# The first attention layer ordered by pairs of heads with both batches together, and loads held back until needed

## The edit

TensorE's order in the first layer becomes, for each pair: scores of both batches, values of both batches (of the pair before), q, k, turn of the first unit, v of both batches, turn of the second unit. Before, the shape of the tile changes four times in each unit; now it changes three times in each pair. For this the turned probabilities `pt`, and the place in `ps_t` that values are summed in, have two buffers by unit, and `v0` has three; k of a pair goes to the other bank. ScalarE, VectorE and GpSimd follow: ScalarE splits the second unit's exponentials around the k copy and a copy of turned tiles. The last units are ordered by pair too, so the first batch's sum is finished after the turns of the last pair. The third weight part of pair 0 and the weights of pair 1 wait for the first part, those of pair 2 wait for those of pair 1, and the masks, the rows, `wo0` and the weights of later layers are issued behind the first layer's, one set for each pair. Splits of a call into its two halves elsewhere leave the instructions the same.

```diff
-UNITS0 = [(m, b) for m in range(PAIRS - 2) for b in range(B)] + [(m, b) for b in range(B) for m in (PAIRS - 2, PAIRS - 1)]
+UNITS0 = [(m, b) for m in range(PAIRS) for b in range(B)]
+V_SLOTS = 3
...
-    + [(use, bank) for m in range(2, PAIRS) for use, bank in ((f"q0_{m}", 0), (f"v0_{m}_0", 1), (f"k0_{m}", 0), (f"v0_{m}_1", 1))]
+    + [(use, bank) for m in range(2, PAIRS) for use, bank in ((f"q0_{m}", 0), (f"k0_{m}", 1), (f"v0_{m}_0", 0), (f"v0_{m}_1", 1))]
...
-        pt = sb("pt", [P, 2, 512])
+        pt = sb("pt", [P, 2, 2, 512])
...
             load_first(1)
             sp.dma_start(col[:], cols).then_inc(col_loaded, 16)
+
+            sp.wait_ge(w_first_loaded[0], 16)
+            load_first(2)
             load_w(1)
-            load_first(2)
             sp.dma_start(ident[:], ident_in).then_inc(ident_loaded, 16)
+
+            sp.wait_ge(w_loaded[1], 16)
             load_w(2)
...
+            later = {3: [(wo0, wo0_t, wo0_loaded)], 4: [(row, rows.broadcast_to([P, N_ROWS]), row_loaded)],
+                     5: [(a1_w, wa1, wa1_loaded)], 6: [(a2_w, wa2, wa2_loaded)], 7: [(a3_w, wa3, wa3_loaded)]}
             for m in range(RAW, PAIRS):
 
                 bank, before = USES[f"v0_{m - RAW}_{B - 1}"]
                 sp.wait_ge(w_ready[bank], before + 1)
                 load_w(m)
-                if later and m % 2 == 1:
-                    dst, src, loaded = later.pop(0)
+
+                sp.wait_ge(w_loaded[m % RAW], 16 * (m // RAW + (m % RAW > 0)))
+                for dst, src, loaded in later[m]:
                     sp.dma_start(dst[:], src).then_inc(loaded, 16)
...
# TensorE, the loop
-            for n in range(TAIL):
-                m, b = UNITS0[n]
-                turn0(n)
-                if n == 0:
-                    piece0_v(1, 0)
-                    piece0_v(1, 1)
-                    scores0(n + 2)
-                elif n < TAIL - 1:
-                    scores0(n + 2)
-                piece0("qk"[b], m + 2)
-                values0(n)
-                piece0_v(m + 2, b)
...
+            for m in range(1, PAIRS - 2):
+
+                scores0(2 * m + 2)
+                scores0(2 * m + 3)
+                values0(2 * m)
+                values0(2 * m + 1)
+                piece0("q", m + 2)
+                piece0("k", m + 2)
+                turn0(2 * m + 2)
+                for b in range(B):
+                    piece0_v(m + 2, b)
+                turn0(2 * m + 3)
+
+            scores0(TAIL + 2)
+            scores0(TAIL + 3)
+            values0(TAIL)
+            values0(TAIL + 1)
...
+            out0(0, PAIRS - 1, 0)
+            turn0(TAIL + 2)
+            out0(0, 2, 1)
+            turn0(TAIL + 3)
+            values0(TAIL + 2)
...
+            values0(TAIL + 3)
+            out0(2, 3, 1)
+            out0(PAIRS - 1, PAIRS, 0)
+            out0(3, PAIRS, 1)
             k1(0)
             q1(0)
-            turn0(TAIL + 3)
-            out0(3, PAIRS - 1, 1)
             scores(1, 0, 0)
             v1(0)
-            values0(TAIL + 3)
             scores(1, 0, 1)
...
# VectorE, the loop
+            for m in range(1, PAIRS - 2):
+                row_max0(2 * m + 2)
+                row_max0(2 * m + 3)
+                recip(2 * m + 2, 4)
+                copy_q0(m + 2)
+                copy_k0(m + 2)
+                copy_pt(2 * m + 2)
+                copy_v0(m + 2, 0)
+                recip(2 * m + 3, 4)
+                copy_v0(m + 2, 1)
+                copy_pt(2 * m + 3)
...
# ScalarE, the loop
-            for n in range(TAIL):
-                m, b = UNITS0[n]
-                copy_pt(n)
-                (copy_q0, copy_k0)[b](m + 2)
-                copy_o0(n)
-                if n < TAIL - 1:
-                    exps0(n + 2)
-                if b == 0 and m + 3 < PAIRS:
-                    round_w(m + 3)
...
+            for m in range(1, PAIRS - 2):
+                if m + 3 < PAIRS:
+                    round_w(m + 3)
+                exps0(2 * m + 2)
+                copy_o0(2 * m)
+                copy_o0(2 * m + 1)
+                copy_q0(m + 2)
+                exps0(2 * m + 3, (0, 1))
+                copy_k0(m + 2)
+                copy_pt(2 * m + 2)
+                exps0(2 * m + 3, (2, 3))
+                copy_pt(2 * m + 3)
...
# GpSimd, the loop
+            for m in range(1, PAIRS - 2):
+                split_w(m + 2)
+                normalize(2 * m + 2)
+                normalize(2 * m + 3)
```

More of the change, by code:

```diff
@@ L399, in copied, with stay_awake @@
                 pe.wait_ge(w_copied[bank], before + 1)
+            def stay_awake(columns):
+                pe.matmul(ps_s[:, 0, 0, 0:columns], zeros[:, 0:P], zeros[:, 0:columns], start=True, stop=True)
             def piece0(what, m):
@@ L414, in piece0 @@
                         if m == 0 and t % 3 == 0:
+                            if s == 1 and c == 0 and what == "q":
+                                stay_awake(LEN)
                             pe.wait_ge(z_split, s + 1)
@@ L506, in _ @@
             for _ in range(3):
-                pe.matmul(ps_s[:, 0, 0, :], zeros[:, 0:P], zeros, start=True, stop=True)
+                stay_awake(B * LEN)
             piece0("q", 0)
@@ L515, in _ @@
             piece0("k", 1)
+            for b in range(B):
+                piece0_v(1, b)
             pe.wait_ge(ident_loaded, 16)
-            for n in range(TAIL):
-                m, b = UNITS0[n]
-                turn0(n)
-                if n == 0:
-                    piece0_v(1, 0)
-                    piece0_v(1, 1)
-                    scores0(n + 2)
-                elif n < TAIL - 1:
-                    scores0(n + 2)
-                piece0("qk"[b], m + 2)
-                values0(n)
-                piece0_v(m + 2, b)
-            scores0(TAIL + 1)
+            turn0(0)
+            scores0(2)
+            piece0("q", 2)
+            turn0(1)
+            scores0(3)
+            values0(0)
+            values0(1)
+            piece0("k", 2)
+            turn0(2)
+            for b in range(B):
+                piece0_v(2, b)
+            turn0(3)
+            for m in range(1, PAIRS - 2):
[6 more added lines that the diff above has]
+                turn0(2 * m + 2)
+                for b in range(B):
+                    piece0_v(m + 2, b)
[4 more added lines that the diff above has]
+            values0(TAIL + 1)
             pe.wait_ge(row_loaded, 16)
             pe.wait_ge(wo0_loaded, 16)
-            turn0(TAIL)
-            scores0(TAIL + 2)
             start_sum(0)
[L538 to L543, removed]
-            start_sum(1)
-            out0(PAIRS - 2, PAIRS, 0)
+            start_sum(1)
+            out0(0, PAIRS - 1, 0)
[3 more added lines that the diff above has]
+            values0(TAIL + 2)
             def scores(layer, b, u, halves=(0, 1)):
@@ L617, in values1 @@
                         for p in range(2):
-                            turned = pt[:, jt, (p * 2 + e) * P:(p * 2 + e + 1) * P]
+                            turned = pt[:, n % 2, jt, (p * 2 + e) * P:(p * 2 + e + 1) * P]
                             row_o, row_sum = (part * 2 + p) * 32, ((1 - part) * 2 + p) * 32
@@ L748, in values3 @@
                     for half in range(2):
-                        turned = pt[:, half, p * P:(p + 1) * P]
+                        turned = pt[:, n % 2, half, p * P:(p + 1) * P]
                         row_o, row_sum = (g % 2) * 64 + half * 32, (1 - g % 2) * 64 + half * 32
@@ L799, in _ @@
             scores(1, 0, 3)
-            turn(1, 0, 2)
+            turn(1, 0, 2, (0,))
+            turn(1, 0, 2, (1,))
             scores(1, 1, 0)
             values(1, 0, 2)
-            turn(1, 0, 3)
+            turn(1, 0, 3, (0,))
+            turn(1, 0, 3, (1,))
             v1(1)
@@ L809, in _ @@
             scores(1, 1, 2, (0,))
-            turn(1, 1, 0)
+            turn(1, 1, 0, (0,))
+            turn(1, 1, 0, (1,))
             out_product(1, 0)
@@ L814, in _ @@
             scores(1, 1, 2, (1,))
-            turn(1, 1, 1)
+            turn(1, 1, 1, (0,))
+            turn(1, 1, 1, (1,))
             scores(1, 1, 3)
@@ L825, in _ @@
             values(1, 1, 2)
-            turn(1, 1, 3)
+            turn(1, 1, 3, (0,))
+            turn(1, 1, 3, (1,))
             inner(1, 0, 1)
@@ L843, in _ @@
             scores(2, 0, 1)
-            turn(2, 0, 0)
+            turn(2, 0, 0, (0,))
+            turn(2, 0, 0, (1,))
             values_in3()
@@ L847, in _ @@
             l2in(1)
-            turn(2, 0, 1)
+            turn(2, 0, 1, (0,))
+            turn(2, 0, 1, (1,))
             q2(1)
@@ L854, in _ @@
             scores(2, 1, 1)
-            turn(2, 1, 0)
+            turn(2, 1, 0, (0,))
+            turn(2, 1, 0, (1,))
             turn_norm(2, 0)
@@ L859, in _ @@
             inner(2, 0, 0)
-            turn(2, 1, 1)
+            turn(2, 1, 1, (0,))
+            turn(2, 1, 1, (1,))
             inner(2, 0, 1)
@@ L876, in _ @@
             scores(3, 0, 1, (1,))
-            turn(3, 0, 0)
```

(145 more changed lines are left out.)

123 lines of the change are left out of this document (69 added, 54 removed).

## The computation

```
# layer 0, for each of 16 batch elements (2 a core)
h = concat over the two halves c of the 256 positions of Wqkv[c] @ z[..., half c] + Winj[c] @ ctx[..., half c]
q, k, v = split(h)                                  # 16 heads of 64
score = einsum('bndi,bndj->bnij', q + r_w_bias, k) / sqrt(64)
prob  = softmax(score, axis=-1)
attn  = einsum('bnij,bndj->bndi', prob, v)
x     = Wo @ attn + bo + z
x     = (x - mean(x)) / sqrt(var(x) + 1e-5)
# layers 1 to 3: attention over keys of ctx (and of x), mlp with gelu (1, 2), norms
```

## Baseline

| | |
|---|---|
| time, median of 3 | 255.65 us (255.53 to 256.04) |
| time of the profiled execution | 256.72 us |
| its span, slowest core | 254.9 us |
| TensorE busy | 232.1 us, 91% |
| VectorE, ScalarE, GpSimd busy | 63%, 58%, 33% |
| chain that ended last | TensorE 75%, VectorE 15%, ScalarE 4%, DMA 3% |
| TensorE's longest wait in the first 125 us | 3.0 us, for the low part of z |
| second half of z, issue to landing | 6.89 us, landed at 8.61 us |
| step from one q/k projection matmul to the next | 0.12 us |

### Profiler output for the unedited kernel

One profiled execution on the slowest core, in us unless ns is written; L12 is line 12 of the kernel. 1 busy time (PEld: TensorE's weight loads), 2 busy tenths in 40 slices (PEclk: granted clock), 3 DMA queues, 4 the chain that ended last, 5 costly groups with the idle time before them and its releaser, 6 DMA issues.

```text
span 254.9 us, 5358 instructions; the slowest of 8 cores (252.5 to 254.9 us)
## 1 busy us (share of the span) xinstructions
PE 232.1 (91%) x2122; PEld 188.8 (74%) x2122; DVE 160.2 (63%) x308; ACT 148.4 (58%) x412; POOL 84.2 (33%) x76
## 2 busy tenths in 40 slices
PE   7599999999999999899999999999989999787661
PEld 2498888878888788797878788787749788655550
DVE  2238566455666453357998961837793449999943
ACT  3248476576766645326755686036659159989910
POOL 6044274744637414420300228676020301000101
PEclk9679999999999999999999999999999999999995
DMA  5999519406200000000993000000000000000000
GB/s 129 286 360 324 156 17 254 129 16 171 90 0 3 0 4 0 3 0 0 269 278 118 1 3 3 0 0 3 0 1 3 0 3 0 4 0 3 0 23 21
DMA packets 4696, 17.02 MB, mean 67 GB/s; under 512 B 704, under 2 KB 2496, under 8 KB 4032
## 3 DMA queue, kind: packets, MB, share of 16 engines
q1 hardware_dynamic: 4672, 16.68, 22.0%
HBM read 16.42 MB, written 0.26 MB: 65 GB/s over the span
## 4 chain that ended last, share of the span: by engine, by line
PE 75%; DVE 15%; ACT 4%; DMA 3%; issue 2%; SPq 0%; POOLq 0%; ACTq 0%; POOL 0%; DVEq 0%
PE ps_w L416 11%; PE ps_t L477 6%; PE ps_w L428 6%; PE ps_s L607 6%; PE ps_s L445 6%; PE ps_t L467 6%; PE ps_t L568 4%; DVE probs L1083 4%; PE ps_w L660 4%; DVE negmax L1091 3%; PE ps_w L669 3%; PE ps_s L622 3%; PE ps_s L669 3%; DMA z_raw<-ctx_dram 3%; PE ps_w L499 3%; DVE sums_inv L1098 2%
## 5 line engine op out<-in xcount | busy, mean ns | idle before, releaser
L1535 ACT ACTIVATE probs<-probs,negmax 128x128 f32<-128x128 f32 (+1 forms) x128 | 44.0, 418 | 15.4 <-DVE negmax L1091 15.1
L1702 POOL TENSOR_TENSOR probs<-probs,rsum 128x1024 f32<-128x1024 f32 (+1 forms) x16 | 29.4, 1840 | 40.2 <-DVE rsum L954 39.5
L1484 ACT ACTIVATE probs<-ps_s,negmax 128x256 f32<-128x256 f32 x64 | 29.6, 480 | 2.1 <-DVE negmax L959 1.8
L1542 ACT COPY pt<-ps_t 128x512 f32<-128x512 f32 x40 | 21.6, 582 | 13.9 <-PE ps_t L568 13.6
L1098 DVE RECIPROCAL sums_inv<-ps_s 64x128 f32<-64x128 f32 (+1 forms) x20 | 19.1, 956 | 15.3 <-PE ps_s L624 7.5
L1091 DVE TENSOR_REDUCE negmax<-probs 128x4 f32<-128x512 f32 (+1 forms) x40 | 26.6, 673 | 0.6
L416 PE MATMUL ps_w<-z_hi,w_hi 128*128 128x256 f32 x64 | 20.6, 322 | 3.4 <-DVE z_lo L980 3.0
L568 PE MATMUL ps_t<-ident,probs 128*128 128x128 f32 x160 | 21.9, 277 | 0.6 <-ACT probs L1535 0.6
L568 PEld LDWEIGHTS ps_t<-ident,probs 128*128 128x128 f32 x160 | 17.9, 141 | 4.8 <-issue 2.4
L1083 DVE SCALAR_TENSOR_TENSOR probs<-ps_s,mask_t 128x512 f32<-128x512 f32 x24 | 16.4, 683 | 6.6 <-PE ps_s L700 3.8
L1692 POOL TENSOR_TENSOR w_lo<-w_raw,w_hi 128x1024 fp32r<-128x1024 f32 x7 | 16.6, 2371 | 11.5 <-ACT w_hi L1463 11.5
(11 more groups left out here) (165 smaller groups left out, 531.6 us busy)
## 6 DMA issues: line engine op xcount, KB each, us to landing
w_raw<-w_dram SPq DMA_DIRECT2D x7, 768.0 KB, 6.6
m_w<-wm_dram SPq DMA_DIRECT2D x2, 2048.0 KB, 13.6
a_w<-wa_dram SPq DMA_DIRECT2D x2, 1024.0 KB, 10.6
row<-rows_dram SPq DMA_DIRECT2D x1, 1376.0 KB, 12.6
w_raw<-w_dram SPq DMA_DIRECT2D x3, 256.0 KB, 7.7
a_w<-wa_dram SPq DMA_DIRECT2D x1, 704.0 KB, 8.5
wo<-wo_t_dram SPq DMA_DIRECT2D x1, 512.0 KB, 13.0
z_raw<-x_dram SPq DMA_DIRECT2D x1, 256.0 KB, 2.8
```

The source lines that it names most:

```text
L1484: ins = nc.scalar.activation(probs[:, slot, j * LEN:(j + 1) * LEN], ps_s[:, n % 2, h, it * LEN:(it + 1) * LEN], ACT.Exp, bias=negmax[:, sl ...
L1535: ins = nc.scalar.activation(part, part, ACT.Exp, bias=negmax[:, n % 4, j:j + 1], scale=1.0)
L1702: nc.gpsimd.tensor_tensor(pv, pv, rsum[:, n % 4, first:4].unsqueeze(2).broadcast_to(list(pv.shape)), ALU.mult).then_inc(probs_ready, 1)
```

## On the chip

The kernel now needs 6.7% more time.

| | before | after |
|---|---|---|
| median time | 255.85 us (4 runs) | 274.16 us (271.17 to 275.1, 4 runs) |
| ratio | | 1.0672 (95%: 1.0573 to 1.0771) |
| time of the profiled execution | 256.72 us | 273.31 us |
| its span, slowest core | 254.9 us | 271.5 us |
| TensorE busy | 91% | 86% |

What follows compares the result with a forecast made beforehand. The prediction took the second softmax's queue to make TensorE, gapless before, idle 2 us a pair, 12.1 us against 11.0. Its terms, 5.5 + 1 - 2 - 1, gave about +3.5 us: 259 us, range 251 to 263.5.

Steps and rivals of the forecast that it cites:

- the terms for the start and the end: Start: first pair about 1 us more, earlier z about 2 us less; end of first layer: about 1 us less.
- Fewer changes of tile shape leave TensorE 10.0 us of work a pair, 0.2 us for each change: First layer's loop: eight shape changes a pair become three, 0.2 us each; TensorE alone would need 10.0 us a pair.
- The second softmax is late by 2 us, and a pair takes 12.1 us: Before a pair's second turn: normalisation ends at 11.3 us, TensorE could turn at 9.2; the pair takes about 12.1 us.
- Scores and values of both batches take 0.85 + 0.85 + 1.95 = 3.65 us: TensorE's work ahead of q in each pair: scores 1.7 us and values 1.95 us.
- The first pair costs about 1 us more, the earlier z gives 2 back: Kernel's start: the new order costs about 1 us; held-back loads bring z's second half about 2 us sooner.
- The end of the first layer gains 1 us net: Into layer 1: missing first-layer work and late keys cost about 1 us, set against vanished idle; entered as -1.
- 5.5, -1 and -1: Loop's five pairs 5.5 us more; start 1 us more less 2 us for earlier z; end 1 us less.

## Afterwards

### Why the prediction was right in its side and wrong in its size

It was forecast that the kernel gets slower, to 259 us within 251 to 263.5. It became slower, to 274.2 us (273.3 without the slowest execution). The main cause of the measured time is a wait in each pair of heads: the new order makes TensorE idle 1.8 us before the second turn of a pair, which alone turns the gain of the order into a loss, and behind this idle the granted clock of seven of the eight cores falls to 0.50 for most of the scores and values that follow. With TensorE kept busy in the wait, by two matmuls whose result is not read, the kernel took 265.55 us, 7.8 less; with the wait itself taken away, by giving the second softmax precedence on ScalarE and VectorE, it took 259.58 us, 13.7 less. That is about three quarters of the 17.5 us lost. The rest is ahead of the loop and at the end of the first layer. The clock is not the whole miss: without the fall the kernel took 265.55 us, still above the range, as the terms for the start and the end had the wrong sign.

- **Fewer changes of tile shape leave TensorE 10.0 us of work a pair, 0.2 us for each change.** Right in kind, too large in size. A pair took 11.0 us before. At full clock it took 12.20 with 1.83 of waiting, and with the second softmax first 10.93 with 0.52 of another wait: 10.4 us of work either way, so about 0.13 us a change, if all of the gain is theirs.
- **The second softmax is late by 2 us, and a pair takes 12.1 us.** Right where the clock held: on core 6 a pair took 12.20 us and TensorE waited 1.8 us in it, and with TensorE kept busy in the wait it took 12.20 us on all cores. That the second softmax stands too far back in the queues holds as well: with ScalarE's q copy and k copy moved behind the second exponentials, and VectorE's reciprocal forward, the wait was gone; the two moves were not run apart. But the path was not the one named, and that the sum met the 12.2 is in part luck. The forecast ran over ScalarE to the last exponentials. On core 4 these ended at 75.56 us, and the reciprocal began only at 75.89, as in VectorE's queue it stood behind the low part of k, a copy of turned tiles and a copy of v (0.69, 0.60 and 0.33 us on the chain). The two paths happen to be 0.3 us apart.
- **Scores and values of both batches take 0.85 + 0.85 + 1.95 = 3.65 us.** This is the step that failed most. It took their durations from the loop of a kernel whose TensorE never idled there. They took 3.50 us on core 6 and 5.02 us on core 4, whose clock was granted at 0.66 in the mean of that stretch. The pair took 13.7 us in place of 12.2. On core 4 six such stretches, five in the loop and one behind it, are 9.1 us at 1.5 each; the kernel with TensorE kept busy gave back 7.8. The forecast itself had found the idle of 2 us a pair, and did not ask what it does to the clock, although the trace of before had a warning: behind its wait of 3.0 us at the start the clock was at 0.50 for the next 4.86 us.
- **The first pair costs about 1 us more, the earlier z gives 2 back.** The gain is missing. The second half of z landed 1.07 us sooner on the slowest cores (5.82 us from its issue, 6.89 before) and 0.8 in the mean of all cores, not 2. At the loop's start core 6 stands at 37.68 us. Before, it stood at 41.82 with 4.63 us more of work done (q 1.62, values 1.01, v 1.09, scores 0.91), so at 37.19: half a microsecond lost where one was to be won. The new order of the loads alone, in the old order of the work, made the kernel slower, 258.47 against 255.78 us, since the third weight set then comes late for ScalarE's queue, and the clock falls behind the wait of up to 3.7 us. In the new order of the work the kernels with and without it differ by about 1.2 us in its favour, not clear of the spread.
- **The end of the first layer gains 1 us net.** Wrong in sign. From the scores of the last pair to the first turn of layer 1, core 6 took 127.77 - 99.09 = 28.7 us at full clock. The same work took 25.8 before on this core: its turn of unit 13 ended at 97.20 us, with 4.97 us done of what the new order does later, and the turn began at 118.05. VectorE normalises the second batch before the first masked scores of layer 1; with that put back behind them the kernel took 1.7 us less. What is left is that layer 1 waits for the first batch, 1.6 us for its spread queries and 0.7 us ahead of its keys and queries.

Together, on core 6 at full clock: 6.4 us for the loop's five pairs (61.4 against 55.0), 0.5 for its lead-in and 2.9 for the end are 9.8 us, where the forecast added up 5.5, -1 and -1. The kernel in which the clock is kept up is 9.8 us over the one before.

What makes the clock fall is known in part. In the loop of the changed kernel the idle is needed: with TensorE kept busy in the wait the same run of half-sized tiles kept 1.00 on all cores. The run of half-sized tiles behind the wait is not what does it: the falls came 1.0 to 1.7 us after the wait, when at most half of the scores had run. In the kernel before, given a longer normalisation of every second unit, a wait of 2.8 us brought the fall on seven of eight cores, six of them in the wait or the turn behind it; at the start of the kernel before a wait of 3.0 us brought it with full tiles behind. Counted over the cores of the profiled executions, a fall followed none of 40 waits of 1.56 us in that kernel, 36 of 47 of 1.8 us in the changed one, and 7 of 8 of 2.8 us. The length is thus the nearest difference, but no run has changed it alone: the 1.56 and 1.8 us also stood in different orders of TensorE's work. Length is not all of it either. Core 6 kept 1.00 through 68 us of the changed kernel, core 1 fell only from its third pair on, and in the fastest execution (271.17 us) three cores show 0.991. What decides that is open.

### What to carry to other kernels

Before an order of work is changed on an engine that runs without a gap, add up the chain of the other engines between two of its steps, in their queue order; a wait of 1.8 us in 12.2 turned a gain of 0.6 us a pair into a loss of 1.2. If such a sum leaves TensorE idle, price the work behind the idle at the lower clock as well: here this was 1.5 us for each 1.8 us of wait that a fall followed. The queue orders of the other engines should be changed with the main one: with the second exponentials and the second reciprocal moved forward the same new order lost 3.8 us in place of 17.5. When a wait is put into a kernel to test a cause, read its length from the trace before the result is used: here it came out at 1.56 us where 1.8 was meant.

### What was not expected of the hardware

- The granted clock fell after waits of only 1.8 us, with TensorE busy 87% of the loop, and did so again in each pair; the lower step is 0.21 us where the upper is 0.12.
- Waits of 1.56 us in another order of TensorE's work left the clock at 1.00 through the loop, 40 times in 40; the wait of 2.8 us behind them lowered it on seven of eight cores, on two of them before TensorE had begun again.
- A core of the changed kernel whose clock had fallen behind one of these waits fell again behind each later one.
- One core of eight, running the same program at the same time, kept its clock through the loop: 263.5 us against 269.1 to 271.5 for the others.
- Loads issued in order of need and one behind another can make a kernel slower through its slowest core. In one execution core 3 took 251.8 us and core 0 took 257.7, with the issue of the second weight set 1.4 us apart; 2.4 us of the difference was work at the lower clock behind the longer wait.
